# Taking the identity products out of TensorE's waits in an eight-layer kernel

### What does this kernel compute?

```python
x = x + _L0_attn_ref(_layernorm(x), ...)   # ga: grouped attention
x = x + _L0_ffn_ref(_layernorm(x), ...)    # lo: local stack, 6 layers, 16 heads, window 32
x = x + _L1_attn_ref(_layernorm(x), ...)   # ca: chunk attention
x = x + _L1_ffn_ref(_layernorm(x), ...)    # gf: gated feed-forward
x = x + _L2_attn_ref(_layernorm(x), ...)   # ma: register and memory attention
x = x + _L2_ffn_ref(_layernorm(x), ...)    # lt: local stack, 2 layers, 8 heads, window 64
x = x + _L3_attn_ref(_layernorm(x), ...)   # la: latent attention
x = x + _L3_ffn_ref(_layernorm(x), ...)    # rf: routed feed-forward
return x
```

### Which lines change?

`keep_clock` and all its calls go; nothing is put in their place, and the order of all other instructions stays. The waits around the calls stay as they were.

```diff
...
 WAITING = 11
-
-
-def keep_clock(pe, bank, ident, count):
-
-    for _ in range(count):
-        pe.matmul(bank[:, 0:P], ident[:], ident[:], start=True, stop=True)
 class NormStream:
...
                 .then_inc(self.rstd_ready, 1)
     def tensor(self, pe):
-
-        keep_clock(pe, self.psum[7], self.ident, self.waiting)
         if self.zT is not None:
             for b in range(SEQ):
                 for t in range(NT):
...
                         return
                     n = qk_of[u, what]
                     pe.wait_ge(*free[B_T])
-                    if (i, n) == (0, 0) and QC == 1:
-
-                        keep_clock(pe, psum[B_T], ident, FIRST_WAIT)
                     pe.wait_ge(qr_ready.sem, qr_ready.done(i, n))
                     for p in range(PC):
                         last = pe.transpose(psum[B_T][:, p * P:(p + 1) * P], qr[:, n % 4, p * P:(p + 1) * P], ident[:])
...
                     ps = psum[B_S[u % 2]]
                     pe.wait_ge(sd_ready.sem, sd_ready.done(i, u - 2))
-                    if u == 0 and QC == 1:
-
-                        keep_clock(pe, ps, ident, KEY_WAIT)
                     pe.wait_ge(qk_moved.sem, qk_moved.done(i, needed[u]))
                     if i == 0 and u == 0:
                         pe.wait_ge(mask_ready, 1)
...
                     if not has(f):
                         return
                     pe.wait_ge(*free[B_T])
-                    if f == N - 1:
-
-                        keep_clock(pe, psum[B_T], ident, LAST_WAIT)
                     pe.wait_ge(fhn_ready.sem, fhn_ready.done(f))
                     for t in range(NT):
                         last = pe.transpose(psum[B_T][:, t * P:(t + 1) * P], fhn[:, t, :], ident[:])
...
                     if c == 0 and f % SEQ == 0:
                         pe.wait_ge(*weights(ffn_w, f))
                     pe.wait_ge(*free[bank])
-                    if c == 0 and f == N - 1:
-                        keep_clock(pe, psum[bank], ident, LAST_WAIT // 2)
                     if c == 0:
                         pe.wait_ge(fhT_moved.sem, fhT_moved.done(f))
                     n = P if c < 2 else HLAST
...
                         return
                     s = f // SEQ % 2
                     pe.wait_ge(*free[B_DOWN])
-                    if f == N - 1:
-                        keep_clock(pe, psum[B_DOWN], ident, LAST_WAIT // 2)
                     pe.wait_ge(hu_ready.sem, hu_ready.done(f, HCH - 1))
                     for t in range(NT):
                         for c in range(HCH):
...
                 def turn_p(u):
                     pe.wait_ge(pT_ready.sem, pT_ready.done(u - 1))
-                    if u == UNITS - 1:
-
-                        keep_clock(pe, psum[B_PT], ident, LAST_WAIT)
                     pe.wait_ge(p_ready.sem, p_ready.done(u))
                     for pair in range(4):
                         cols = slice(pair * P, (pair + 1) * P)
...
                 def turn_o(g):
                     pe.wait_ge(x_done.sem, x_done.done(g - 1))
-                    if g == TILES - 1:
-                        keep_clock(pe, psum[B_Y], ident, LAST_WAIT // 2)
                     pe.wait_ge(on_ready.sem, on_ready.done(2 * g + 1))
                     pe.transpose(psum[B_Y][:, 0:P], on[:, g % 2].rearrange("p h d -> p (h d)"), ident[:])\
                       .then_inc(oT_ps.sem, 1)
```

### Where does the old version spend its time?

One profiled execution on the slowest core, in us unless ns is written; L12 is line 12 of the kernel. 1 busy time (PEld: TensorE's weight loads), 2 busy tenths in 40 slices (PEclk: granted clock), 3 DMA queues, 4 the chain that ended last, 5 costly groups with the idle time before them and its releaser, 6 DMA issues. The chain is left out here.

```text
span 1003.1 us, 24822 instructions; the slowest of 8 cores (993.2 to 1003.1 us)
## 1 busy us (share of the span) xinstructions
PE 855.3 (85%) x7416; PEld 597.5 (60%) x7471; DVE 653.0 (65%) x1606; ACT 530.4 (53%) x1041; POOL 503.4 (50%) x499
## 2 busy tenths in 40 slices
PE   4997669989899899998999986787778889878898
PEld 3775445666656666566566665456555656657566
DVE  4876567877888777887788873573556665633433
ACT  0343456876768768677686772342225556533221
POOL 6000488786787877878778780203035644500000
PEclk9999799999999999999999999998868878777899
DMA  8100032145225425215412130530502210200000
GB/s 261 53 10 9 11 73 44 39 95 132 44 44 146 81 44 144 48 39 120 111 39 49 40 75 2 148 107 6 182 1 37 38 23 17 38 2 1 1 1 11
DMA packets 139203, 59.30 MB, mean 59 GB/s; under 512 B 122913, under 2 KB 135714, under 8 KB 137922
## 3 DMA queue, kind: packets, MB, share of 16 engines
q1 hardware_dynamic: 139074, 57.71, 24.3%
HBM read 29.90 MB, written 0.52 MB: 30 GB/s over the span
## 5 line engine op out<-in xcount | busy, mean ns | idle before, releaser
L458 POOL TENSOR_TENSOR lo_rn<-lo_ssq,lo_power 128x8 f32<-128x8 f32 x96 | 169.9, 1774 | 16.8 <-DVE lo_ssq L558 16.1
L475 POOL TENSOR_TENSOR lo_t<-lo_qc,lo_table 128x256 f32<-128x256 f32 x192 | 149.0, 802 | 58.3 <-ACT lo_qc L797 49.1
L963 PE MATMUL bank<-lo_wqkv,lo_hT 128*128 128x512 f32 x288 | 143.0, 600 | 6.0 <-ACT lo_sq L805 3.8
L571 DVE TENSOR_TENSOR lo_t<-lo_qc,lo_table 128x512 f32<-128x512 f32 x96 | 74.9, 780 | 10.6 <-ACT lo_qc L797 7.5
L118 POOL MEMSET n_power<- 128x2 f32 x8 | 0.8, 101 | 155.9 <-POOLq L1266 81.4
L980 PE MATMUL bank<-ident_sb,lo_qr 128*128 128x128 f32 x384 | 60.8, 281 | 16.1 <-DVE lo_hu L676 10.9
L592 DVE TENSOR_TENSOR lo_qr<-lo_t,lo_rn 128x512 f32<-128x512 f32 x96 | 65.2, 688 | 13.5 <-POOL lo_t L487 12.2
L980 PEld LDWEIGHTS bank<-ident_sb,lo_qr 128*128 128x128 f32 x384 | 41.9, 142 | 52.7 <-issue 52.7
L487 POOL TENSOR_TENSOR lo_t<-lo_t 128x512 f32<-128x512 f32 x48 | 61.1, 1273 | 17.8 <-DVE lo_t L571 17.7
L549 DVE TENSOR_REDUCE lo_ssq<-lo_sq 128x8 f32<-128x512 f32 x96 | 64.1, 678 | 4.5 <-ACT lo_sq L805 4.5
L963 PEld LDWEIGHTS bank<-lo_wqkv,lo_hT 128*128 128x128 f32 x288 | 46.2, 190 | 30.0 <-issue 28.3
(11 more groups left out here) (345 smaller groups left out, 1940.6 us busy)
## 6 DMA issues: line engine op xcount, KB each, us to landing
lo_vw<-lo_vtok SPq DMA_DIRECT2D x180, 128.0 KB, 3.4
lo_wqkv<-in_lo_Wqkv_dram SPq DMA_DIRECT2D x6, 1536.0 KB, 7.9
rf_W<-in_rf_W_dram SPq DMA_DIRECT2D x2, 2048.0 KB, 10.5
lt_vw<-lt_vtok SPq DMA_DIRECT2D x28, 128.0 KB, 3.0
lo_wo<-in_lo_Wo_dram SPq DMA_DIRECT2D x6, 512.0 KB, 8.9
lo_w<-in_lo_W_dram SPq DMA_DIRECT2D x6, 341.0 KB, 7.1
lt_wqkv<-in_lt_Wqkv_dram SPq DMA_DIRECT2D x2, 768.0 KB, 6.7
lo_w<-in_lo_W_dram SPq DMA_DIRECT2D x6, 192.0 KB, 7.1
```

The lines of the kernel that those rows point to most:

```text
L458: pool.tensor_tensor(out=rn[:, n % 4, :], in0=ssq[:, n % 4, :], in1=power[:], op=ALU.pow)\
L475: last = pool.tensor_tensor(out=dst[:, :, o:o + 32], in0=src[:, :, s:s + 32], in1=table[:, i // SEQ % 2, u // 2, row, o:o + 32].unsqueeze( ...
L571: dve.tensor_tensor(out=fresh(t1[:, n % TB, :], HD), in0=fresh(qc[:, n % 4, :], HD), in1=table[:, i // SEQ % 2, t, row, :].unsqueeze(1).to ...
L963: pe.matmul(psum[bank][:], hT[:, i % 2, t * P:(t + 1) * P], wqkv[:, i // SEQ % 2, col:col + CW], start=True, stop=True).then_inc(qkv_ready ...
```

### How long did it take before?

| | |
|---|---|
| time, median of 3 (lowest to highest) | 1007.08 us (1006.39 to 1008.9) |
| time of the profiled execution | 1004.65 us |
| span of the profiled core (core 4), of all cores | 1003.1 us, 993.2 to 1003.1 us |
| mean granted TensorE clock, over the cores | 0.936 to 0.960 |
| PE (TensorE matmul) busy | 855.3 us, 85% |
| PEld (weight load) busy, overlapping PE | 597.5 us, 60% |
| DVE (VectorE), ACT (ScalarE), POOL (GpSimd) busy | 653.0, 530.4, 503.4 us |
| L65, the identity products | 334 records, PE busy 51.9 us, idle before them 12.6 us |

### Faster or slower?

New time over old: 1.0083, so slower.

Without the identity products the kernel took 1014.34 us (median of 20 runs), before 1006.83 us (median of 20): 1.0083 times as long, 95% interval 1.0064 to 1.0101. The forecast was 1016 us.

The account below looks back on a forecast made before the run. At the joints a chain through VectorE, GpSimd, TensorE and ScalarE sets the time, and the matmuls behind bound the next stage. 14 us lost to the clock minus 5 us gained adds 9 us to 1006.83: 1016 us, range 1004 to 1028.

Parts of the forecast that it names:

- The clock turns against the change: At joints between stages, the clock's rise must come on real matmuls instead of products; net +9 us, slower given 0.70.
- Six places where a stage now starts slowly: Six joints where the stage behind starts faster than its clock allows; each pays 2.35 us, 14 us in all.
- The products hold real work up: Over three norms, the second stack's end and its sequences, data wait for products; removing them gains 5 us.
- the short waits at the starts of the second stack's sequences: At the second stack's sequences, products briefly delay real work; their removal is part of the 5 us gain, share not given.
- The forecast's mechanism: At joints, products lift TensorE's granted clock from 0.50; without them real matmuls behind run at the lower level, 2.35 us each.

### Why the sum came out right and two of its terms did not

The kernel became 0.83% slower (1006.83 to 1014.34 us) because TensorE's clock now falls in waits that identity products had filled, and real matmuls on the path then run at a granted 0.50, the lower of its two levels (1.2 instead of 2.4 GHz). The lengths of modules below are medians over the cores of one profile each, for the second stack without cores that were held at a third level of the clock, 0.81. With all products kept at their places but cut to one column each, the gated feed, the memory attention and the routed feed took 19.9, 40.1 and 71.3 us: as with the products gone (20.0, 40.6, 71.2) and not as before (17.7, 38.5, 69.2). So it is the work that helped, not the instructions. The Trainium skill says in "TensorE: Matmul & The Clock Gate", section "What's actually happening", that the default state is throttled and activity releases the throttle; the traces agree: in the second stack the clock was 0.50 behind a stretch of 2.49 us without products, where it was 1.00 with them in it.

Point by point:

- *The clock turns against the change, and the time goes up by about 9 us.* Right in kind and in sum: 7.5 us between the medians.
- *Six places where a stage now starts slowly pay 2.35 us each, 14 us.* The price was good where a norm's products stand directly before dense matmuls: gated feed +2.3, memory attention +2.1, routed feed +2.0 us, 6.4 together. The count was wrong, as far as it can be read (the six are not named). Taking out the norms' products alone left both local stacks no longer than before (526.7 against 527.5 us, and 160.1 against 164.0): the second stack's first scores came 1.1 us later, but those of its second sequence 0.1 us later. The latent attention paid 0.1 us.
- *The products hold real work up, and 5 us come back.* At some places they did. On five cores of before they ran at the low clock ahead of the gated feed (5.04 instead of 2.69 us), and it took 17.7 us there against 16.7 on core 0, where they and the matmuls behind them ran at the high one. But what came back was lost again at once (core 6 of both): in the second stack the first projections now start 5.2 us after the norm's start instead of 5.8, and take 3.75 instead of 1.95 us; in the last sequence its norm's transposes come 3.6 us after the shifted tokens instead of 4.7, and the hidden layer behind them takes 4.70 instead of 2.76 us.
- *Part of the 5 us comes from the short waits at the starts of the second stack's sequences.* This step failed, with the wrong sign; the forecast does not say how much it booked there (a later estimate is 2 us). With the 32 products ahead of these sequences' first scores taken out alone, that stack grew from 164.0 to 168.6 us. Before, the mask product behind them still waited 0.19 to 0.30 us for ScalarE (on all five cores at the high clock that have its record), so they held nothing up; they held the clock. Without them the first scores of the four sequences ran in 1.63 to 1.98 instead of 1.08 us on core 6, and the hidden layer's 12 matmuls in up to 3.61 instead of 2.86. With these 32 alone put back into the kernel without products, the four cores that were not held at 0.81 took 164.5 us, where all eight took 168.2 without any.
- *Why the sum held all the same.* This was luck. The forecast's mechanism is the one that the runs show, but not its places: the heads of the stacks and the latent attention cost little or nothing that can be read, fewer places paid than were counted, and the second stack's loop was counted as a gain and lost 4 us. The errors nearly cancel: 6.4 + 4.2 = 10.6 us for the modules that can be read, against 14 - 5 = 9. And the 4.2 us of the second stack are themselves a difference of two: up to its last scores it lost 7.0 us (134.7 to 141.7, core 6), and from there to its end it took 26.5 us instead of 29.9, mainly because the clock fell later in that part (eight matmuls of the projection back took 1.13 us at its start, before 2.04). On core 1 of before, where the clock did not fall early either, that part took 26.9 us.
- *Why the kernel lost less than its cores.* In the two profiles the median span of the cores grew by 13.8 us (996.8 to 1010.6), the slowest core's by 9.4 (1003.1 to 1012.5). The slowest core of the profile before had lost time already: cores 4 and 5 ran most of the second stack at a granted 0.81, in 173.8 and 169.2 us, the other six in 160.4 to 164.6. No core of the profile after was held there. That the same makes up the 7.5 us between the medians of 20 runs is likely, but not shown.

Open: what the first stack and the chunk attention pay, since their lengths differ by more between the cores of one run (525.9 to 533.8 and 46.9 to 50.5 us before) than between the kernels. Open too: what decides whether the clock falls early in the second stack's last part. At the products that shift the tokens it was low (1.09 instead of 0.63 us) on six cores of before, on none of after, and on all eight with only the products of the stacks and the chunk attention gone.

### What carries over to other kernels?

Before work that "only fills a wait" is taken out of TensorE, look at what runs behind the wait: where dense matmuls on the path follow, the filling pays (about 2 us at each of three norms here); where the stage behind waits for other engines again soon after, a slow head can be caught up (1.1 us at the second stack's first scores, 0.1 us at its second sequence; that those waits are the cause was not tested). Whether filler delays real work shows in what its successor waits for: if that is still another engine (0.19 us for ScalarE here), taking it out gains nothing there. An earlier start is no gain if the work that starts then runs at the lower clock (3.75 us for the first projections here, instead of 1.95). Test clock and instruction order apart by keeping the instructions and taking their work away.

### What was not expected of the hardware?

- A level between the two. Some cores ran the middle of the second stack at a granted 0.81, at a price of some 5 to 13 us: cores 4 and 5 before (173.8 and 169.2 us against 164.0), 6 and 7 without the norms' products (172.9 and 170.8 against 160.1), 2 and 3 without the 32 products (177.2 and 179.1 against 168.6), 2 to 5 with those alone (171.1 to 177.1 against 164.5). The Trainium skill describes a peak-current limiter in "TensorE: Matmul & The Clock Gate", section "Seeing it yourself", that takes the whole die to 13/16 (81.2%). The level agrees; but in two of these profiles it was one pair of a die, with the other pair at 0.97 to 1.00 from 760 to 850 us. Here the measurement decides.
- The products made the high clock likelier, not certain. In the profile before, with the products ahead of them, the gated feed's 12 matmuls took 5.39 us on six cores, but 6.95 and 7.02 us on cores 1 and 3, where the products had run at the high clock; on core 4 the granted clock was 0.55 while the products ran (682 to 688 us) and 1.00 at the matmuls. And in the drain of the second stack six of the eight cores fell to 0.50 in spite of the same instructions before it.
